# Mask rows over 128 partitions and both strips, and an early table load on ScalarE

## What was changed

The two mask-row operands grow from 2 to 128 partitions. VectorE sets them to zero at the start and then writes their first two rows as before. In the keys' placement, one matmul over 128 rows writes both strips of 256 columns, where two matmuls over 2 rows wrote one strip each. ScalarE computes the tanh of a zero as its first instruction.

```diff
-        neg_rows = sb("neg_rows", [2, NB, T], F32R)
-        neg_place = sb("neg_place", [2, 128], F32R)
+        neg_rows = sb("neg_rows", [128, NB, T], F32R)
+        neg_place = sb("neg_place", [128, 128], F32R)
+        primed = sb("primed", [128, 1])
...
                     pe.wait_ge(neg_rows_ready, 2)
+                    mm(o[:, :].rearrange("p (j t) -> p j t", j=2), neg_place[:, :], neg_rows[:, b, :].unsqueeze(1).to_broadcast([128, 2, T]), True, False)
                     for j in range(2):
                         blk, to = 128 * (2 * k + j), o[:, T * j:T * j + T]
-                        mm(to, neg_place[:, :], neg_rows[:, b, :], True, False)
                         mm(to, place0[:, 2, blk:blk + 128], kh[:, b, :], False, False)
...
                     act.dma_start(first[:, :], a["first"]).then_inc(first_loaded, 16)
+                    act.wait_ge(warm_set, 1)
+                    nc.scalar.activation(primed[:, :], warm[:, 0:1], ACT.Tanh)
...
                     dve.wait_ge(first_loaded, 16)
-                    nc.vector.tensor_copy(neg_place[:, :], negs[:, 2:130]).then_inc(neg_rows_ready, 1)
-                    nc.vector.tensor_scalar(neg_rows[:, :, :], mrow2[:, :, :], -1.0, negs[:, 0:1], ALU.add, ALU.mult).then_inc(neg_rows_ready, 1)
+                    dve.wait_ge(neg_blank, 2)
+                    nc.vector.tensor_copy(neg_place[0:2, :], negs[:, 2:130]).then_inc(neg_rows_ready, 1)
+                    nc.vector.tensor_scalar(neg_rows[0:2, :, :], mrow2[:, :, :], -1.0, negs[:, 0:1],
+                                            ALU.add, ALU.mult).then_inc(neg_rows_ready, 1)
...
             nc.vector.memset(warm[:, :], 0.0).then_inc(warm_set, 1)
+            nc.vector.memset(neg_place[:, :].bitcast(F32), 0.0).then_inc(neg_blank, 1)
+            nc.vector.memset(neg_rows[:, :, :].bitcast(F32), 0.0).then_inc(neg_blank, 1)
```

More of the change, by code:

```diff
@@ L307, in flamingo_kernel @@
         one_row_set, mrow_spread, mrow_ready = sem("one_row_set"), sem("mrow_spread"), sem("mrow_ready")
-        place0_blank, place1_blank = sem("place0_blank"), sem("place1_blank")
+        place0_blank, place1_blank, neg_blank = sem("place0_blank"), sem("place1_blank"), sem("neg_blank")
         place0_ready = [sem("place0k_ready"), sem("place0q_ready")]
```

## What the kernel has to compute

```python
q = jnp.einsum('oc,bct->bot', Wq, target) + bq[None, :, None]
k = jnp.einsum('oc,bcs->bos', Wk, source) + bk[None, :, None]
...
dot = jnp.einsum('bhdt,bhds->bhts', q, k) / math.sqrt(HEAD_DIM)
mask = target_mask[:, :, :, None] * source_mask[:, :, None, :]
dot = mask * dot - (1.0 - mask) * NEG
amap = jax.nn.softmax(dot, axis=-1) * mask
```

## Where the time went without the edit

| | before |
|---|---|
| time, median of 3 runs | 138.77 us (137.74 to 139.4) |
| time of the profiled execution | 140.63 us |
| its span on the slowest core | 138.5 us |
| TensorE matmul busy | 128.5 us (93%) |
| TensorE weight loads busy | 85.0 us (61%) |
| VectorE busy | 92.6 us (67%) |
| ScalarE busy | 77.7 us (56%) |
| GpSimd busy | 22.5 us (16%) |
| chain that ended last | TensorE 80%, issue 6%, GpSimd 5%, VectorE 3%, ScalarE 3% |

### Its profile

The page is one execution under the profiler, slowest core; times in us unless marked ns, Lnnn a source line. Parts: engine busy times, 40 slices in busy tenths (PEclk is TensorE's granted clock), DMA queues, the critical chain, the costliest instruction groups (busy, mean ns, idle before and its releaser), DMA issues.

```text
span 138.5 us, 3527 instructions; the slowest of 8 cores (129.4 to 138.5 us)
## 1 busy us (share of the span) xinstructions
PE 128.5 (93%) x1374; PEld 85.0 (61%) x1374; DVE 92.6 (67%) x202; ACT 77.7 (56%) x142; POOL 22.5 (16%) x47
## 2 busy tenths in 40 slices
PE   6929999999989999999999999999999979899992
PEld 4615685474545555555688987665556535699970
DVE  0256803386698998993979637995999398085631
ACT  0654334546745966777499271577759857823310
POOL 8758000001000000040810610120000300010000
PEclk9995555555999999999999999999999999999999
DMA  4999999804500071000060000063072150000001
GB/s 122 198 254 213 198 172 314 297 37 47 104 7 0 2 127 30 0 5 5 0 104 0 5 0 0 0 88 71 5 114 43 12 101 5 5 0 2 0 33 43
DMA packets 4519, 9.56 MB, mean 69 GB/s; under 512 B 660, under 2 KB 2454, under 8 KB 4504
## 3 DMA queue, kind: packets, MB, share of 16 engines
q0 software_dynamic: 1296, 4.26, 19.4%
q1 hardware_dynamic: 3064, 4.82, 11.8%
q10 hardware_dynamic: 144, 0.27, 0.7%
HBM read 13.34 MB, written 0.26 MB: 98 GB/s over the span
## 4 chain that ended last, share of the span: by engine, by line
PE 80%; issue 6%; POOL 5%; DVE 3%; ACT 3%; ACTq 0%; POOLq 0%; DVEq 0%
PE psum L452 63%; PE od L452 16%; POOL V L1001 1%; POOL idx L982 1%; ACT masks L414 1%; ACT L770 1%; POOL rstd L989 1%; DVE xn L811 1%; ACT P L752 1%; POOL place L1017 1%; POOL place L1016 1%; DVE masks L410 1%; POOL kl L1035 1%; PE psum L627 0%; DVE x L955 0%
## 5 line engine op out<-in xcount | busy, mean ns | idle before, releaser
L882 DVE TENSOR_REDUCE mx<-psum 128x4 f32<-128x1024 f32 x24 | 28.9, 1222 | 16.1 <-PE psum L452 16.1
L752 ACT ACTIVATE P<-psum 128x1024 f32<-128x1024 f32 x24 | 23.6, 1022 | 12.2 <-PE psum L452 11.8
L452 PE MATMUL psum<-masks,table 128*32 128x512 bf16 (+2 forms) x432 | 26.0, 377 | 1.7 <-issue 0.9
L414 ACT ACTIVATE masks<-idx,relu_bias 128x2048 bf16<-128x2048 bf16 (+2 forms) x9 | 16.5, 1836 | 5.2 <-PE psum L452 5.1
L452 PEld LDWEIGHTS psum<-masks,table 128*32 128x32 bf16 x432 | 10.8, 99 | 11.7 <-issue 5.1
L410 DVE TENSOR_SCALAR masks<-idx,tables 128x2048 bf16<-128x2048 bf16 (+2 forms) x27 | 17.9, 695 | 0.0
L982 POOL DMA_DIRECT2D idx<-in_indices x9 | 5.3, 586 | 51.3 <-ACT masks L414 33.5
L452 PE MATMUL od<-P,V 128*32 128x256 f32 x192 | 12.8, 384 | 0.0
L452 PE MATMUL od<-P,ones 128*32 128x256 f32 x192 | 12.6, 380 | 0.0
L452 PE MATMUL psum<-KT,QT 26*128 26x256 f32 (+1 forms) x96 | 11.9, 347 | 0.6 <-ACT P L752 0.2
L989 POOL TENSOR_TENSOR rstd<-rstd,mhalf 128x1 f32<-128x1 f32 x8 | 4.9, 614 | 38.7 <-DVE rstd L798 38.7
(11 more groups left out here) (134 smaller groups left out, 211.2 us busy)
## 6 DMA issues: line engine op xcount, KB each, us to landing
idx<-in_indices POOLq DMA_DIRECT2D x6, 512.0 KB, 5.2
w<-in_L_ffn_w SPq DMA_DIRECT2D x2, 1024.0 KB, 16.8
k_raw<-in_k SPq DMA_DIRECT2D x2, 512.0 KB, 10.7
idx<-in_indices POOLq DMA_DIRECT2D x2, 352.0 KB, 11.0
V<-in_v SPq DMA_DIRECT2D x1, 512.0 KB, 16.1
idx<-in_indices POOLq DMA_DIRECT2D x1, 384.0 KB, 4.3
later<-in_later SPq DMA_DIRECT2D x1, 325.0 KB, 20.8
first<-in_first ACTq DMA_DIRECT2D x1, 261.0 KB, 3.3
```

The costliest lines, as they stand in the source:

```text
L414: engine.activation(to, source, ACT.Relu, bias=relu_bias[:, j:j + 1], scale=(-1.0, 1.0)[j]).then_inc(index_masks_ready["act"], 1)
L452: return nc.tensor.matmul(o, l, r, start=start, stop=stop, skip_group_check=True)
L752: nc.scalar.activation(P[:, slot:slot + PAIR, :, :].rearrange("p u s t -> p u (s t)"), score_banks(name, b, k), ACT.Exp, scale=L.scale).th ...
L882: nc.vector.tensor_reduce(mx[i][:, b, :, PAIR * k:PAIR * k + PAIR].rearrange("p s u -> p u s"), score_banks(name, b, k).rearrange("p u (s ...
```

## Forecast, written ahead of the run

The core whose TensorE clock stays low longest sets the end. Savings of 1.3 + 0.5 us give 127.7 us, plus 2.1 us about 130 if all hold, 137 if one falls long; forecast 131.5 us, range 128.5 to 138.0.

## Measured

Change in run time: -6.2%.

The changed kernel takes 131.94 us (median of 4 runs, 130.19 to 132.84), where the kernel before took 139.09 us beside it (4 runs, 137.74 to 139.48). The ratio is 0.9383, with a 95% interval of 0.9181 to 0.9585; it is formed from the runs in which neither die was disturbed, so it is not the quotient of the two medians.

The account below looks back on a forecast made before the run.

Parts of the forecast that it names:

- More cores will hold their clock, and the time goes to 131.5 us: TensorE's clock: with 128-row matmuls and less idle time ahead, more cores hold it; forecast 131.5 us, faster by over 1% 0.76.
- the sum under it: End of a core with an undisturbed clock: about 1.3 + 0.5 = 1.8 us earlier, near 127.7 us.
- one short fall on one core: Case between all cores holding their clock, about 130 us, and one falling for long, 137 us; basis for 131.5 us.
- Sparsely filled matmuls count for little in what holds the clock: Mask rows' matmuls filling 2 rows of 128: core 1's clock fell to 0.93, then 0.50, with TensorE busy 2.00 of 2.00 us.
- At most four weight loads of 0.181 us, 0.7 us, are saved: Mask rows' matmuls go from eight to four with the same columns, saving at most 0.7 us of weight loads.
- The early table load brings the input up to 1.28 us forward: Moved ahead, ScalarE's table load brings kf and normalized input forward; TensorE's 3.09 us idle on core 7 becomes about 1.8 us.
- A core at full clock ends near 127.7 us: Span of a core with an undisturbed clock: about 1.8 us earlier than before, near 127.7 us.
- The way to the other side: TensorE only waits longer for transfers, all cores fall early and as long as core 7 or longer: 141 us; slower 0.08.

## Afterwards

### Why the prediction came out right, and what in it did not

**The cause.** The kernel gained because the mask rows' matmuls no longer differ in their rows from the matmuls around them. Each strip of the placement turned from a matmul over 2 rows to two over 128 and back, and such a strip took 0.74 us; with all three over 128 rows it took 0.36 us. With those turns TensorE's clock fell for long on many cores: before, 72 of 120 observed cores had a mean granted clock under 0.965, and after, none of 32. The rows decide it: with the early table load in both and one mask-row matmul for each strip in both, the kernel took 138.24 us over 2 rows and 131.17 us over 128. With the mask rows' half of the change alone the kernel took 131.54 us, with the table load's half alone 138.24 us, beside 139.38 us before. Of the 7.1 us between the medians, 1.7 us are seen on cores that held full clock (129.4 to 127.7 us of span); the other 5.4 us go with the low clock of the slowest core.

**More cores will hold their clock, and the time goes to 131.5 us.** The size was right: 131.94 us. In the changed kernel's profiled execution no core fell in the placement. But holding was not the whole mechanism. With the mask rows' half alone, five of eight cores of one execution still fell at about 10.8 us, after TensorE had waited 2.48 us for the normalized input on the core shown; they were back before 15 us, where core 7 of the kernel before fell at the same place and stayed at half until after 34 us. A short fall cost little: the five spanned 128.1 to 128.4 us. Length is not decided by the rows alone, though: with the table load alone, over 2 rows, one core was also back after some 3.4 us. That the time came so near to the forecast is in part luck, as the sum under it, taken up below, was mis-sized in two places. And 131.5 us itself, one short fall on one core, was set between 130 and 137 us and not worked out.

**Sparsely filled matmuls count for little in what holds the clock.** As it stood, this step was not borne out. It was read from one core that fell during the 2-row matmuls, and a coincidence in time was taken for a rule about rows. The padded rows are zeros, so the 128-row matmul holds no more data than the 2-row one, and it gained all the same. And the gain did not grow with the rows covered: over 32 and over 64 rows, each strip, the kernel took 138.40 and 138.28 us, and 12 of 48 and 14 of 40 cores were low, against 16 of 32 over 2 rows. Half of the array covered helped no more than a quarter. What went with the clock was the turn between few rows and 128, which these kernels have in each strip. With half of the turns left (2 rows, both strips in one matmul) 3 of 32 cores were low; they stand in two of four executions, 135.16 and 136.44 us, while the other two took 131.7 us, so how the clock depends on the number of turns is not shown.

**At most four weight loads of 0.181 us, 0.7 us, are saved.** The first mis-sized term; 0.5 us of it went into the sum. The four placement steps went from 5.75 to 3.31 us on core 0, 2.4 us. The matmuls that I counted as saved were worth nothing: eight over 128 rows took 131.17 us. The loss lay between the matmuls, where a count of them and their durations does not show it; from start to start it does. The Trainium skill, "TensorEngine Tiling (Array Packing)", section "Key Properties", says that a switch of tiling mode drains TensorE. The strips fit that: a 2-, 32- or 64-row matmul among 128-row ones gives 0.74 us, a 128-row one 0.36 us. The drain itself is seen in no trace here.

**The early table load brings the input up to 1.28 us forward.** It did, by 1.24 us (TensorE's matmul on it started at 10.71 us on core 7 before and at 9.47 us on core 3 after). The second mis-sized term is what this is worth: I put it at 1.3 us of the end on a core at full clock. Alone it was worth 0.4 us there (129.4 to 129.0), and 138.24 against 139.38 us on the chip, inside the spread of the kernel before. The 3.09 us of idle time that I read were those of core 7, whose clock fell. On the cores at full clock, 0, 2, 3 and 4, TensorE had waited only 0.16 to 0.41 us for this input, and with the table load alone the matmul started 0.36 us earlier on core 0. The load itself took 1.28 us in both kernels. The Trainium skill, "ScalarE: Activation LUTs", section "What ACT_TABLE_LOAD costs", gives about 1283 ns for it, and the traces agree.

**A core at full clock ends near 127.7 us.** Met exactly (127.7 us), by two errors that cancel, which is luck. The mask rows' half alone brought 1.6 us (129.4 to 127.8) where the sum had 0.5, and the table load brought 0.4 us alone and 0.1 us on top of it where the sum had 1.3. The placement gave 2.4 us; part of it went into a wait that the sum lacked, for the first chunk of lookup indices, which landed at 16.07 us on core 3 of the new kernel: 1.19 us there and 0.85 us on core 0. The first mask started at 16.17 us, and at 16.18 us before as well, so an earlier TensorE only waits for it.

**The way to the other side**, that an earlier start makes TensorE wait more for transfers and the clock fall everywhere, has its first half in the traces: the wait for the indices is new. It can end in a fall. With 128 rows in each strip's own matmul, two cores of one execution waited 1.05 and 1.06 us for the masks made from them, fell right behind it, and were back by 25 us; they spanned 129.0 and 128.9 us, the longest of the eight. In the changed kernel core 2 waited 0.93 us there and 0.43 us for a maximum from VectorE at 19.9 us; its clock fell between 20 and 21 us and was back at 27 us, and its span of 130.2 us was the longest. So a fall in the kernels with 128 rows can last some 7 us. But not all cores fell, and none for as long as core 7 before.

What stays open is why the turns keep the clock down, and how far they do so by themselves: on core 7 before, the last turn was at about 25 us, and the clock was at half until after 34 us, through score and lookup matmuls that the change leaves as they are. The runs vary the turns, the matmuls over fewer than 128 rows and the longer strips together, so which of them keeps the clock down is not shown. Where a fall begins varies from core to core in each kernel. Waits for an input go with many of the falls and not with all: over 64 rows one core fell at 15 us after TensorE had been busy throughout from 5 us on.

### What to carry to other kernels

Read a stage of short matmuls from start to start, not by durations or busy share: a small matmul between full ones can cost more than it computes, and here padding it with zero rows up to the full 128 took a strip from 0.74 to 0.36 us, while 32 or 64 rows left it at 0.74 us. When cores differ by the granted clock, look at how long a fall lasts and at what TensorE does in it, not only at what started it. And before crediting an earlier start, look for the next transfer whose landing does not move with it.

### What was not expected of the hardware

- TensorE counted busy for 5.00 of 5.00 us at half clock, in three stretches in a row, did not bring its clock back (core 7 before, 15 to 30 us); 2-row and 128-row matmuls alternated in it until 19 us and from 23 to 25 us. With the mask rows' half of the change alone, a core that fell at the same place was back by 14 us. Elsewhere, with 128 rows too, falls of some 7 us are seen (core 2 after, from between 20 and 21 us to 27 us).
- The cost of a pair of turns is the same for 2, 32 and 64 rows: a strip of 0.74 us in each. Per pair it is 0.74 - 0.36 = 0.38 us at full clock.
- In the last stage core 0 of the changed kernel had a mean granted clock of 0.81 in each of three stretches of 5 us from 115 us on, and spanned 129.5 us against 127.5 us of core 3, which had 0.92 there. With the long early falls gone, this and the fall at 20 us on core 2 are the largest differences of clock left between the cores of that execution.
